# A state-space, attention and mixture-of-experts block: replicated rows by DMA in place of TensorE

### Which function is being tuned?

```python
# L0 attention: selective state space, E = 512 channels, N = 16 states each
dt = softplus(x_ssm[..., -1:] * dt_w[:, 0] + dt_b)      # step size, per token and channel
A = -exp(A_log)
def step(h, inp):                                        # over 2,048 tokens
    dt_t, B_t, C_t, u_t = inp
    dA = exp(dt_t[..., None] * A)
    h = dA * h + (dt_t * u_t)[..., None] * B_t[:, None, :]
    y_t = sum(h * C_t[:, None, :], axis=-1) + D_param * u_t
    return h, y_t
...
# L1 FFN: 32 experts of inner width 96, every token through every expert, weighted by its routing weight c_e
gu = x @ w_gu.T
g, u = split(gu, 2)
h = silu(g) * u
acc = acc + h @ w_d.T * c_e[:, None]
```

### Which lines change?

Step sizes are stored to DRAM once a chunk, and each group's eight rows are loaded with each row broadcast to 16 partitions, into one of eight decay tiles; ScalarE takes the exponential in place. Driven inputs are copied two groups at a time into four banks. The multiply by B of group K+1 is issued ahead of the scan of group K. The freed banks give the next chunk's preparation a bank of its own, and its slots in the loop move. In the experts' stage the routing weights are kept in float32 in DRAM, one row an expert, and each item's 128 partitions of weights are loaded by broadcast into a ring of six tiles. The three-part split of the weights and the selecting matmul are gone.

```diff
-    DECAYS = 6
+    DECAYS = 8
-    DT, U, Y, WORK = 0, 2, 5, 6
+    U, PRE, Y, WORK = 0, 4, 5, 6
+    steps_d = nc.dram_tensor("step_sizes", (E, T), F32).ap()
...
 # SyncE
+    def store_steps(k):
+        sp.wait_ge(s_dt, k + 1)
+        sp.dma_start(rows_of(steps_d)[:, :, k * CHUNK:(k + 1) * CHUNK], v[:]).then_inc(s_dtd, 16)
+    def load_rows(src, dst, K):
+        k, s, i, j = K // GROUPS_A, K % GROUPS_A // PER_SLICE, K % PER_SLICE // 4, K % 4
+        first = s * P + 32 * j + GROUP * i
+        channels = src[first:first + GROUP, k * CHUNK:(k + 1) * CHUNK].rearrange("d (o t) -> d o t", o=1).broadcast_to([GROUP, N, CHUNK])
+        return sp.dma_start(dst, channels)
+    def load_steps(K):
+        if K % GROUPS_A == 0:
+            sp.wait_ge(s_dtd, 16 * (K // GROUPS_A + 1))
+        if K >= DECAYS:
+            sp.wait_ge(s_scan, K - DECAYS + 1)
+        load_rows(steps_d, decay[:, K % DECAYS, :], K).then_inc(s_dtr[K % DECAYS], 16)
...
 # ScalarE
     def make_decay(K):
-        act.wait_ge(s_dtf, K + 1)
-        if K >= DECAYS:
-            act.wait_ge(s_scan, K - DECAYS + 1)
-        act.activation(decay[:, K % DECAYS, :], banks[:, DT + K % 2, :], ACT.Exp, scale=a_rep[:, column(K)]).then_inc(s_exp, 1)
+        act.wait_ge(s_dtr[K % DECAYS], 16 * (K // DECAYS + 1))
+        act.activation(decay[:, K % DECAYS, :], decay[:, K % DECAYS, :], ACT.Exp, scale=a_rep[:, column(K)]).then_inc(s_exp, 1)
...
 # VectorE, once a group
-        drive(K)
+        if K == 0:
+            drive(K)
+        if K + 1 < ALL:
+            drive(K + 1)
         scan(K)
...
 # TensorE
-    def fill(K_dt, K_u):
...
+    def fill(q):
+        K = 2 * q
+        s, i, j = K // PER_SLICE % 2, K % PER_SLICE // 4, K % 4
+        if K % PER_SLICE == 0:
+            pe.wait_ge(s_ulo, K // PER_SLICE + 1)
+        if q >= 2:
+            pe.wait_ge(s_scan, K - 2)
         for part in range(2):
+            for a in range(2):
+                rows = slice(32 * (j + a), 32 * (j + a) + 32)
+                m = pe.matmul(banks[:, U + (K + a) % 4, :], pick[rows, i, :], (du_hi, du_lo)[part][rows, s, :], start=part == 0, stop=part == 1)
+        m.then_inc(s_uf, 1)
...
-        fill(K + AHEAD, K + 2)
+        if u % 2 == 0 and K + 2 < ALL:
+            fill(K // 2 + 1)
...
 # last MLP chunk, TensorE
-        up(j, 2 * (j % 3), w1T, s_gp)
+        up(j, 2 * (j % 2), w1T, s_gp)
...
 # experts, SyncE
-    def load_routing(q, b):
-        sp.dma_start(c_rows[0:WEIGHT_PARTS * PER, b, :], routing[bass.ds(q, 1)].rearrange("q r t -> (q r) t")).then_inc(s_c[b], 16)
+    def load_routing(r, m):
+        b, c, k3 = m // HALF, m % HALF // BLOCKS, m % BLOCKS
+        first = k3 * P
+        while first < (k3 + 1) * P:
+            e = first // INTER
+            end = min((e + 1) * INTER, (k3 + 1) * P)
+            src = routing[bass.ds(r * (2 * PER) + b * PER + e, 1), c * CHUNK:(c + 1) * CHUNK]
+            sp.dma_start(c_ring[first - k3 * P:end - k3 * P, m % HELD, :], src.broadcast_to([end - first, CHUNK])).then_inc(s_c[m % HELD], 16)
+            first = end
...
 # experts, VectorE
-        dve.tensor_tensor(hid[:, m % 2], gu[:, m % 2], banks[:, 4 + m % 2, :], ALU.mult).then_inc(s_hid, 1)
+        dve.wait_ge(s_c[m % HELD], r * (32 * USES) + 32 * (m // HELD + 1))
+        dve.tensor_tensor(hid[:, m % 2], gu[:, m % 2], c_ring[:, m % HELD, :], ALU.mult).then_inc(s_hid, 1)
...
 # experts, TensorE
-        pe.matmul(banks[:, 4 + m % 2, :], row_sel[:, k3 * P:(k3 + 1) * P], c_rows[:, b, cols], start=True, stop=True).then_inc(s_uc, 1)
```

More of the change, by code:

```diff
@@ L148, in state_space_and_mlp @@
+        s_du = sem("du"); s_dtd = sem("dt_stored"); s_uhi = sem("du_hi"); s_ulo = sem("du_lo"); s_uf = sem("u_filled"); s_bp = sem("b_part")
+        s_dtr = [sem(f"dt_rows{n}") for n in range(DECAYS)]; s_exp = sem("decay"); s_drive = sem("drive"); s_scan = sem("scan"); s_keep_h = sem("h_last"); s_gated = sem("gated")
+        s_skip = sem("skip"); s_ysum = sem("ysum"); s_yz = sem("yz"); s_op = sem("op"); s_res = sem("res"); s_mv = sem("mv");
         s_ln = sem("ln"); s_x1 = sem("x1"); s_x1T = sem("x1T"); s_x1f = sem("x1f"); s_gp = sem("gate_part"); s_gate = sem("gate"); s_lp = sem("lin_part"); s_hid = sem("hid")
@@ L176, in _ @@
                         sp.dma_start(dst, src).then_inc(s, 16)
+                def store_steps(k):
[12 more added lines that the diff above has]
+                    load_rows(steps_d, decay[:, K % DECAYS, :], K).then_inc(s_dtr[K % DECAYS], 16)
+                store_steps(0)
+                for K in range(ALL):
+                    k, at = K // GROUPS_A, K % GROUPS_A
+                    if k + 1 < CHUNKS and at == 50:
+                        store_steps(k + 1)
+                    load_steps(K)
             @block.gpsimd
@@ L230, in root @@
                         pool.wait_ge(s_keep, k)
[L231 to L236, removed]
+                    pool.tensor_scalar(var[:], mv[:, :, 1], LN_EPS, None, ALU.add).then_inc(s_ln, 1)
+                    pool.wait_ge(s_ln, n * 4 + 1)
+                    pool.tensor_tensor(rstd[:], var[:], half[:, 0:CT], ALU.pow).then_inc(s_ln, 1)
+                    pool.wait_ge(s_ln, n * 4 + 2)
+                    pool.tensor_tensor(shift[:], mv[:, :, 0], rstd[:], ALU.mult).then_inc(s_ln, 1)
+                    pool.wait_ge(s_ln, n * 4 + 3)
                     pool.tensor_scalar(shift[:], shift[:], -1.0, None, ALU.mult).then_inc(s_ln, 1)
@@ L246, in _ @@
                         add_tap(0, e, tap)
-                step_times_u(0)
-                rest_of_dt(0)
-                rest_of_du(0)
+                for s in range(EK):
+                    step_times_u(s)
+                    if s == 0:
+                        rest_of_du(0)
                 def turn(c):
+                    pre = c + 1 < CHUNKS
                     for u in range(64):
@@ L254, in turn @@
                             gate_pair(c * 32 + u // 2)
-                        for s in range(EK):
-                            S = c * EK + s + 1
+                        if u in SPLIT_SLOTS:
+                            S = c * EK + SPLIT_SLOTS.index(u) + 1
                             if S < EK * CHUNKS:
[L258 to L266, removed]
+                                rest_of_du(S)
+                        if pre and u in (46, 48, 50, 52):
+                            step_times_u((c + 1) * EK + (u - 46) // 2)
+                        if pre and u in ADD_SLOTS:
+                            n = ADD_SLOTS.index(u)
                             add_tap(c + 1, n // 3, n % 3)
[L268 to L271, removed]
+                        if c >= 2 and u == 3:
+                            root(c - 2, 1)
+                        if c and u == 16:
                             root(c - 1, 0)
@@ L299, in normalise, with features, history @@
                     i.then_inc(s_xn, 1)
[L301 to L308, removed]
+                def features(k, d, bank=PRE):
+                    if k >= 2 and d == 0:
+                        act.wait_ge(s_zp, (k - 1) * EK)
+                    act.wait_ge(s_xnT, k * DK + d + 1)
+                    act.activation(featT[:, k % 2, d, :], banks[:, bank, :], ACT.Copy, scale=norm_w[:, d:d + 1]).then_inc(s_featT, 1)
+                def history(k, e, bank=PRE):
                     act.wait_ge(s_inp, k * EK + e + 1)
@@ L418, in _ @@
                 act.wait_ge(s_in, 16 * len(in_loads))
-                features(0)
+                for d in range(DK):
+                    features(0, d, WORK + d)
                 for e in range(EK):
-                    history(0, e)
+                    history(0, e, WORK + e % 2)
                     for tap in range(TAPS - 1):
@@ L433, in _ @@
                 act.wait_ge(s_arep, 1)
-                act.activation(a_rep[:], banks[:, Y, 0:GROUPS_A], ACT.Copy, scale=-1.0).then_inc(s_areps, 1)
-                round_dt(0)
+                act.activation(a_rep[:], banks[:, Y, 0:GROUPS_A], ACT.Copy, scale=-1.0).then_inc(s_arep, 1)
                 round_du(0)
-                act.wait_ge(s_areps, 1)
+                normalise(1)
+                act.wait_ge(s_arep, 2)
                 for K in range(AHEAD):
@@ L446, in turn @@
                             make_decay(K)
-                        for s in range(EK):
-                            S = c * EK + s + 1
+                        if u + 2 in SPLIT_SLOTS:
+                            S = c * EK + SPLIT_SLOTS.index(u + 2) + 1
                             if S < EK * CHUNKS:
-                                at = (4, 20, 36, 54)[s]
-                                if u == at:
-                                    round_dt(S)
-                                if u == at + 2:
-                                    round_du(S)
@@ L455, in turn @@
-                        if c >= 2 and u == 7:
+                                round_du(S)
+                        if pre and u in (2, 4):
+                            features(c + 1, (u - 2) // 2)
```

(159 more changed lines are left out.)

320 lines of the change are left out of this document (97 added, 223 removed).

### What did one profiled run look like?

One profiled execution on the slowest core, in us unless ns is written; L12 is line 12 of the kernel. 1 busy time (PEld: TensorE's weight loads), 2 busy tenths in 40 slices (PEclk: granted clock), 3 DMA queues, 4 the chain that ended last, 5 costly groups with the idle time before them and its releaser, 6 DMA issues. The chain is left out here.

```text
span 1836.3 us, 22789 instructions
## 1 busy us (share of the span) xinstructions
PE 1504.8 (82%) x8025; PEld 833.6 (45%) x8025; DVE 1053.8 (57%) x1520; ACT 812.4 (44%) x1135; POOL 611.6 (33%) x479
## 2 busy tenths in 40 slices
PE   3477787888888878977389998999917999999997
PEld 1122232234323522445343534343316888888786
DVE  3477886777677778622836272642455444444345
ACT  4556545653656344321058575767702222222221
POOL 4269566645764555402000000000004222322223
PEclk8576577989788977888799998999958999999998
DMA  4000000000000000000000000000001000000001
GB/s 154 0 1 1 0 1 1 1 1 1 1 1 0 1 1 1 1 1 19 0 2 1 2 1 4 1 2 2 2 30 63 28 28 27 27 26 1 1 0 46
DMA packets 14977, 21.86 MB, mean 12 GB/s; under 512 B 2417, under 2 KB 11505, under 8 KB 14865
## 3 DMA queue, kind: packets, MB, share of 16 engines
q1 hardware_dynamic: 14864, 20.42, 3.3%
HBM read 17.93 MB, written 2.49 MB: 11 GB/s over the span
## 5 line engine op out<-in xcount | busy, mean ns | idle before, releaser
L532 DVE TENSOR_TENSOR_SCAN h<-decay,h_last,banks 128x512 f32<-128x512 f32 x256 | 327.6, 1280 | 31.3 <-ACT decay L286 1.4
L1077 ACT ACTIVATE probs<-banks 128x1024 f32<-128x1024 f32 (+3 forms) x320 | 268.9, 894 | 151.0 <-PE banks L1398 98.9
L194 POOL TENSOR_TENSOR h<-h,c_rep 128x1024 f32<-128x1024 f32 x128 | 301.9, 2358 | 90.8 <-DVE h L532 83.2
L286 ACT ACTIVATE decay<-banks,a_rep 128x512 f32<-128x512 f32 x256 | 173.3, 687 | 316.1 <-PE banks L695 315.5
L1593 POOL TENSOR_TENSOR h_lo<-e_hid,h_hi 128x512 fp32r<-128x512 f32 x96 | 124.3, 1295 | 300.6 <-ACT h_hi L1617 300.6
L695 PE MATMUL banks<-dt_hi,pick 32*128 32x512 f32 x256 | 133.5, 588 | 88.6 <-DVE h L532 35.7
L1609 ACT ACTIVATE silu<-banks 128x512 f32<-128x512 f32 x96 | 57.4, 598 | 332.8 <-PE banks L1727 332.8
L522 DVE TENSOR_TENSOR banks<-banks,b_rep 128x512 f32<-128x512 f32 x256 | 174.2, 681 | 52.7 <-PE banks L701 52.4
L1647 DVE TENSOR_TENSOR gu<-silu,banks 128x512 f32<-128x512 f32 x96 | 66.0, 688 | 226.9 <-PE banks L1734 226.9
L1395 PE MATMUL banks<-qT,kT 128*128 128x512 bf16 (+3 forms) x640 | 167.7, 360 | 33.7 <-issue 20.1
L695 PEld LDWEIGHTS banks<-dt_hi,pick 32*128 32x128 f32 x256 | 50.1, 216 | 257.7 <-issue 156.4
(11 more groups left out here) (241 smaller groups left out, 2839.4 us busy)
## 6 DMA issues: line engine op xcount, KB each, us to landing
gu_raw<-in_gu_wT_dram SPq DMA_DIRECT2D x8, 768.0 KB, 4.5
down_raw<-in_down_wT_dram SPq DMA_DIRECT2D x8, 384.0 KB, 5.0
x_tok<-in_x_dram SPq DMA_DIRECT2D x4, 512.0 KB, 7.7
out_dram<-x_tok SPq DMA_DIRECT2D x4, 512.0 KB, 3.0
in_wT<-in_in_wT_dram SPq DMA_DIRECT2D x1, 1024.0 KB, 5.8
h<-in_w2T_dram SPq DMA_DIRECT2D x1, 1024.0 KB, 7.2
w1T<-in_w1T_dram SPq DMA_DIRECT2D x1, 1024.0 KB, 9.8
w3T<-in_w3T_dram SPq DMA_DIRECT2D x1, 1024.0 KB, 10.9
```

Of the source, the lines that this page charges most:

```text
L194: pool.tensor_tensor(h[:, Q % HELD, j:j + 2, :], h[:, Q % HELD, j:j + 2, :], c_rep[:, c % 2:c % 2 + 1, :].broadcast_to([P, 2, CHUNK]), ALU ...
L286: act.activation(decay[:, K % DECAYS, :], banks[:, DT + K % 2, :], ACT.Exp, scale=a_rep[:, column(K)]).then_inc(s_exp, 1)
L532: dve.tensor_tensor_scan(h[:, Q % HELD, j, :], decay[:, K % DECAYS, :], banks[:, U + K % 3, :], h_last[:, column(K)], ALU.mult, ALU.add).t ...
L1077: act.activation(probs[:, u % RING, 2 * hp:2 * hp + 2, off:], banks[:, 2 * (w % 2):2 * (w % 2) + 2, off:], ACT.Exp).then_inc(s_exp, 1)
```

### What were the times without the change?

| | |
|---|---|
| median of 3 runs | 1838.79 us (1837.9 to 1839.54) |
| the profiled execution | 1838.45 us, span 1836.3 us |
| mean granted TensorE clock | 0.867 of full speed |
| busy: TensorE matmul | 1504.8 us (82%) |
| VectorE | 1053.8 us (57%) |
| ScalarE | 812.4 us (44%) |
| GpSimd | 611.6 us (33%) |
| scans (VectorE, L532) | 256 of 1280 ns, from 79.3 to 777.5 us |
| multiplies by B (VectorE, L522) | 256 of 681 ns |
| routing-weight matmuls (TensorE, L1734) | 96, from 1393.9 to 1818.2 us |
| moved by DMA | 21.86 MB, mean 12 GB/s |

### What did the forecast say?

It took VectorE and TensorE to hold each other up in the scan, neither full, and TensorE to bound the experts. Scan 80 us and experts 22 us saved, 6 us added: 1838.8 - 80 - 22 + 6 = 1743 us, range 1702 to 1788.

### What happened to the run time?

Faster: a run takes 7.3% less time than it did.

The changed kernel takes 1704.47 us (median of 4 runs, 1702.97 to 1708.47), against 1838.43 us before: a ratio of 0.9274, 95% interval 0.9257 to 0.9291, 134 us faster. The profiled execution took 1702.97 us, with a span of 1701.2 us.

A forecast was written before the change was run, and what follows sets the result against it.

The forecast's parts named there:

- TensorE would lose near 30 us of each chunk's busy time: Selective scan: without step-size copies, a pair of groups pays what one paid, freeing near 30 us of each chunk's 131 to 159.
- The scan would gain 80 us: Selective scan: half of the 150 us above the floor is kept, 80 us saved.
- a floor of 550 us: Selective scan, VectorE: 256 groups at 1.98 us take 507 us, other work some 40 us; floor some 550 us.
- Refills with one scan and one multiply in hand would still stall VectorE: Selective scan: bank pairs refill with 1.96 us in hand, less than before, so TensorE's projections and gates still stall VectorE.
- The loads cost nothing: Selective scan: row loads, 256 KB a group and eight deep, move faster than one group's pitch; nothing put for them.
- The rival: Selective scan: row loads or their issue set the pitch; at 3.2 us a group, kernel near 1940 us; chance of slower 0.07.
- Experts: 22 us: Experts' stage, bound by TensorE: 96 selecting matmuls of 0.23 us, all on the path, save 22 us.
- Start 5 us: Before the first scan: step sizes go out to DRAM and back, costing about 5 us.
- last MLP chunk 1 to 2 us: Last MLP chunk: turning over four banks in place of six costs 1 to 2 us.
- routing even: Routing: no change in time expected.

### Why the time fell, and where the prediction was right and wrong

**The main cause.** Of the 134 us, 107 are in the selective scan, and the larger part of those comes from the step sizes no longer passing through TensorE. The kernel before with the loads of step-size rows alone, and nothing else of the change, took 1772.5 us against 1838 us: 66 us less. All of it is in the scan, 624 us in its profile against 698 us; the rest of the kernel took 1059 us in both. Before, each exponential on ScalarE waited for a bank that TensorE filled, and TensorE refilled a bank only when ScalarE had read the one two groups before: a ring of two banks between two engines. 156 of the 256 exponentials stood waiting for TensorE. That alone cost little, as the scans waited for exponentials for 1.4 us in all; but TensorE, which VectorE waits for, stood 35 us waiting for exponentials. The load does away with that ring, its matmuls and their splits at once, and has eight decay tiles in place of six. A tie like the ring, put back into the changed kernel as waits alone, costs 17 us (1721.5 us), and 23 us where TensorE also has the old number of matmuls and VectorE its old order (1761.8 against 1738.3 us). So the ring is a part of the gain and not the whole. How the 66 us divide between ring, matmuls, splits and tiles in the old schedule was not run and stays open.

**The rest of the scan.** The new schedule brings what is left. In the changed kernel, doubling TensorE's copies costs 40 us (1744.6 us), and undoing the order of VectorE costs 16 us (1720.8 us). These do not add: both together cost 34 us (1738.3 us), and in the kernel before the new order is worth nothing (1837.5 us). The moved slots of MLP and gating are worth nothing either: with copies doubled and the old order, the kernel took 1736.0 us with the old slots and 1738.3 us with the new ones. With order, matmuls, tie and those slots all put back, the scan still takes 635 us and not 698. These 63 us stay open: the preparation's own bank and slots, the banks in pairs, and the missing splits of step sizes have no run of their own.

One thing runs along with all of this. The granted clock of TensorE over the scan was 0.79 before, 0.82 with the loads alone and 0.84 in the changed kernel; by these means TensorE had the lower of its two levels for some 290 of 698 us before and some 190 of 591 us after. The clock does not rank the kernels (0.85 with the copies doubled, which is 40 us slower), but part of each gain may pass through it: the four executions of the kernel with the loads alone go from 1766.6 us at a mean clock over the whole kernel of 0.880 to 1778.1 us at 0.872. No run separates this.

Point by point:

- *TensorE would lose near 30 us of each chunk's busy time, since a pair of groups now pays what one paid.* Right in size: from 573 to 463 us over the scan, 28 us a chunk. With the step-size copies gone but the input copies still one group at a time, only 32 us went, so most of the 110 us does come with the pairs. The higher granted clock may have a share in both.
- *The scan would gain 80 us: about half of the 150 us above a floor of 550 us.* This is the term that was mis-sized; it measured 107 us. The half had nothing behind it (and is 75 us, not 80), and the measured time stands only 2.5 us inside the range of 1702 to 1788 us, so that it fell inside is in part luck. The floor came from a pitch of 1.98 us that I took as VectorE's own. About 0.20 us of that is the price of a scan that needs the instruction just ahead of it; the changed order, which stood in the diff, removes it, and the pitch is 1.77 us, at most 54 us less over 256 groups. Only 16 us of these arrive, as undoing the order shows. And the gain was argued from TensorE's freed time, which is worth 40 us when the copies are doubled again; that ScalarE's exponentials hung on TensorE, and TensorE's copies on them, was left out.
- *Refills with one scan and one multiply in hand would still stall VectorE.* Right: that wait grew from 46 to 84 us and is now nearly all of VectorE's waiting in the scan.
- *The loads cost nothing.* Right for the path: with the DMA engines a third busy, ScalarE waits 121 us for loads, but no scan waits for an exponential. The rival, loads that set a pitch of 3.2 us, did not come: the scan ran at 2.3 us a group.
- *Experts: 22 us, for the 96 matmuls of 0.23 us that copied the routing weights.* Nearly right: 18.9 us measured from first to last product, read from the two traces; no run put these matmuls back alone.
- *Start 5 us, last MLP chunk 1 to 2 us, routing even.* Start 3.5 us. The other two went the other way: 6.0 us less after the scan, where the previous chunk's last three down products no longer stand behind the loop (VectorE's wait for them right behind the last scan fell from 6.2 to 2.7 us), and 6.1 us less in the routing, without the three-part split and the wider copy. The prediction looked at the banks of the last chunk and not at what had left it. Neither was isolated by a run; both are read from the two traces, and their causes from the diff.

### What carries over to other kernels?

When several engines pass a tile round in fixed order, look at both directions of each small ring: an engine with time to spare (ScalarE, 52% busy in this scan) can still hold the others up. Look for it in the waits of the engine that the bottleneck waits for (TensorE, 35 us), and not in its own (315 us, of which the scans felt 1.4 us). Moving one of the copies to the DMA engines can pay more than the busy time it takes away, here 66 us for 32 us of TensorE's.

A wait that disappears is no proof of what it cost: with the MLP's old slots the wait for its products came back, from 5 to 24 us over the scan, another wait shrank by 28 us, and the time did not change. And an independent instruction between two dependent ones shortens the pitch, but is worth only what the slowest supplier can follow: 16 us in the changed kernel, 0 us in the kernel before.

### What did the runs show of the hardware?

A scan of 128 x 512 float32 that needs the result of the multiply just ahead of it starts 0.78 us after that multiply, and 0.58 us after it if it needs an older one. The Trainium skill says in "VectorE: DVE Perf Modes", section "The DRAIN you can't avoid", of eight copies in a row that a semaphore after each costs nothing extra. Here every one of these instructions raises a semaphore in both kernels, and what differs is which one the scan waits for: the wait for the result just ahead measures 0.20 us.

The experts' second multiply took 687 ns with its weights in a PSUM bank, and takes a median of 881 ns, at most 1528, with both inputs in SBUF. Where it overlaps GpSimd's subtraction for long enough, its length follows the overlap (the timeline of the changed kernel):

```profile
1399.77 1.29 POOL L1570 TENSOR_TENSOR h_lo<-e_hid,h_hi 128x512 fp32r<-128x512 f32 x1 [2.89 <-ACT h_hi L1594]
1400.00 0.69 DVE L1622 TENSOR_TENSOR gu<-silu,banks 128x512 f32<-128x512 f32 x1
1400.72 0.88 DVE L1627 TENSOR_TENSOR e_hid<-gu,c_ring 128x512 f32<-128x512 f32 x1
```

The overlap is 0.34 us (1400.72 to 1401.06), and 0.34 + 0.54 is 0.88 us; where it is 0.98 us the multiply takes 1.53 us, and where there is none or 0.14 us, 0.69 us. The first multiply, one input in PSUM, lies wholly under the same subtraction and keeps its 0.69 us. The Trainium skill states in "SBUF — State Buffer", section "Who interferes with whom", that a VectorE instruction with two SBUF inputs contends with a GpSimd instruction that reads SBUF. The trace agrees. Little hangs on it here: TensorE is busy for 398 of the stage's 405 us, and what waited for this multiply waited 1.9 us in all.
